# Starting the wide attention's first six units eleven steps sooner

### Which function is being tuned?

```python
x = layernorm(x + L0_attn(x))        # 16 heads of 16, causal
x = layernorm(x + L0_xattn(x, ctx))  # softmax of a normalised similarity
x = layernorm(x + L0_ffn(x))         # quantised x, ternary weights, 256 -> 1024 -> 256
#   g = silu(xq @ sign(Wg).T); u = xq @ sign(Wu).T; (g * u) @ sign(Wd).T
x = layernorm(x + L1_attn(x))        # "wide": 4 groups x 4 query heads of 128, causal, + positions
#   q = x @ wq + bq + pe; k, v = x @ wkv + bkv; softmax(q k / sqrt(128)) v @ wo
x = layernorm(x + L1_xattn(x, ctx))  # 16 heads of 16, causal
x = layernorm(x + L1_ffn(x))         # 16 experts, top 4, and a shared one
```

### What was edited?

Three constants are changed. The first six projections stand two steps sooner (80 to 85 in place of 82 to 87). Unit 0 stands at step 87 in place of 98, and with it units 1 to 5, their transposes and value products, the split of the output weights, and the output projections of batches 0 and 1 (steps 96 and 99 in place of 107 and 110). The second six projections, units 6 to 11 and the end of the stream (step 132) stay at their steps: SECOND_AT and DELAY of the first group, which are counted from WIDE_FROM, grow by eleven.

```diff
         FIRST_STEP = -13
-        WIDE_AT = 67 + SH
-        WIDE_FROM = 83 + SH
+        WIDE_AT = 65 + SH
+        WIDE_FROM = 72 + SH
         WIDE_READY = 89 + SH
-        STEPS_END = {0: WIDE_FROM + 34 if stop > 3 else WIDE_READY, 4: (B - 1) * UN + 23 + SH}
+        STEPS_END = {0: WIDE_READY + 28 if stop > 3 else WIDE_READY, 4: (B - 1) * UN + 23 + SH}
```

### Where does the old version spend its time?

The page is one execution under the profiler, slowest core; times in us unless marked ns, Lnnn a source line. Parts: engine busy times, 40 slices in busy tenths (PEclk is TensorE's granted clock), DMA queues, the critical chain, the costliest instruction groups (busy, mean ns, idle before and its releaser), DMA issues. The chain is left out here.

```text
span 794.1 us, 12779 instructions
## 1 busy us (share of the span) xinstructions
PE 670.3 (84%) x4418; PEld 531.6 (67%) x4454; DVE 445.7 (56%) x971; ACT 279.7 (35%) x639; POOL 190.8 (24%) x226
## 2 busy tenths in 40 slices
PE   6579897675688999998998998488988699999993
PEld 5346554454366889887887887255555588888882
DVE  1243576667766554654653564333562367777777
ACT  3023644743415351550460442012344422222220
POOL 4011001211102340540450432111210123343421
PEclk9579998798799999999999999655998989999997
DMA  6996700000000100110110001863530001111101
GB/s 195 209 302 165 180 16 1 8 27 1 0 1 1 28 17 28 38 35 1 37 39 0 1 2 47 211 142 80 121 81 3 0 10 51 40 59 40 40 20 53
DMA packets 36892, 46.23 MB, mean 58 GB/s; under 512 B 4336, under 2 KB 28784, under 8 KB 36848
## 3 DMA queue, kind: packets, MB, share of 16 engines
q1 hardware_dynamic: 36336, 45.52, 21.5%
q10 hardware_dynamic: 512, 0.13, 0.1%
HBM read 31.81 MB, written 13.63 MB: 57 GB/s over the span
## 5 line engine op out<-in xcount | busy, mean ns | idle before, releaser
L1547 DVE TENSOR_REDUCE nmx<-pS 128x4 f32<-128x1024 f32 (+1 forms) x48 | 58.7, 1224 | 110.0 <-PE pS L520 109.9
L1278 ACT ACTIVATE pbuf<-pTO 128x1024 f32<-128x1024 f32 x48 | 49.1, 1023 | 110.5 <-PE pTO L540 110.4
L1121 POOL TENSOR_TENSOR pbuf<-pbuf,rinv 128x512 f32<-128x512 f32 x48 | 49.9, 1040 | 150.2 <-DVE rinv L1590 150.2
L1268 ACT ACTIVATE pbuf<-pS,nmax 128x128 f32<-128x128 f32 (+1 forms) x128 | 52.3, 417 | 92.5 <-DVE nmax L1584 92.4
L1127 POOL TENSOR_TENSOR rstd<-veps,mhalf 128x2 f32<-128x2 f32 x24 | 16.7, 697 | 209.7 <-DVE veps L1612 209.7
L1385 ACT ACTIVATE sg<-pS 128x512 f32<-128x512 f32 x34 | 20.3, 597 | 103.6 <-PE pTO L733 52.2
L920 PEld LDWEIGHTS pG<-wr,hid 128*128 128x128 f32 x408 | 53.3, 191 | 5.0 <-issue 2.5
L1960 DVE SCALAR_TENSOR_TENSOR X<-pG,cwe,X 128x256 f32<-128x256 f32 x136 | 56.2, 476 | 0.0
L920 PE MATMUL pG<-wr,hid 128*128 128x256 f32 x408 | 54.4, 283 | 2.2 <-DVE X L1960 2.2
L873 PE MATMUL pG<-stk,qr 128*128 128x512 f32 x192 | 51.5, 407 | 5.3 <-DVE prT L1763 3.2
L733 PE MATMUL pS<-XTr,wr 128*128 128x512 f32 x204 | 54.2, 402 | 0.0
(11 more groups left out here) (200 smaller groups left out, 1419.1 us busy)
## 6 DMA issues: line engine op xcount, KB each, us to landing
stk<-qk_stacks SPq DMA_DIRECT2D x64, 192.0 KB, 4.6
wqkv<-in_wexp SPq DMA_DIRECT2D x17, 384.0 KB, 3.0
qk_stacks<-kr SPq DMA_DIRECT2D x8, 512.0 KB, 4.6
qk_stacks<-qr SPq DMA_DIRECT2D x8, 512.0 KB, 4.1
ww<-in_wwide SPq DMA_DIRECT2D x8, 512.0 KB, 3.6
qk_stacks<-kr SPq DMA_DIRECT2D x8, 256.0 KB, 3.3
qk_stacks<-qr SPq DMA_DIRECT2D x8, 256.0 KB, 2.6
X<-in_x SPq DMA_DIRECT2D x4, 256.0 KB, 2.8
```

The lines of the kernel that those rows point to most:

```text
L1121: pool.tensor_tensor(v, v, rinv[:, u % N_P, 0:n].unsqueeze(2).broadcast_to(list(v.shape)), ALU.mult).then_inc(normed.sem, 1)
L1268: e = act.activation(dst[:, h, :], src[:, h, :], ACT.Exp, bias=nmax[:, u % N_P, h:h + 1], accum_out=rsum[:, u % N_P, h:h + 1])
L1278: act.activation(pexp[:, n % N_E, :, :], pTT[:, :, :], ACT.Exp).then_inc(n_exp.sem, 1)
L1547: dve.reduce_max(dst, pSS[:, :, :].rearrange("p e (h k) -> p e h k", h=4 if kind == "first" else 2), AX.X, negate=True).then_inc(n_max.sem, 1)
```

### How long did it take before?

| what | before |
|---|---|
| median of 3 runs | 798.35 us |
| profiled execution | 796.11 us |
| its span on the core | 794.1 us |
| TensorE (PE) busy | 670.3 us, 84% |
| VectorE (DVE) busy | 445.7 us, 56% |
| ScalarE (ACT) busy | 279.7 us, 35% |
| GpSimd (POOL) busy | 190.8 us, 24% |
| granted TensorE clock, mean | 0.911 |

### What was expected?

TensorE was taken to bound the place, with only its idle time and clock able to change; 3 us gained from filling, 4 us lost to the bare chain and 1 us to table switches gave 800.5 us, range 791 to 809 us.

### Did it help?

The kernel now needs 2.1% more time.

The changed kernel took 815.75 us (median of 4 runs, 812.34 to 817.41), the kernel before, in the same comparison, 801.16 us (median of 4). The quotient of the two medians is 1.0182; the ratio estimated from the runs in the chip's faster state alone is 1.0213 with a 95% interval of 1.0159 to 1.0267. So the changed kernel is slower, and whether by more than 2% stays open. The profiled execution took 817.41 us, its span is 815.4 us where before's is 794.1.

A forecast was written before the change was run, and what follows sets the result against it.

The forecast's parts named there:

- the worst case: Bare chain lowers the clock, second six projections take twice their time, 7 us of table loads stand in path: 816 us.
- the sign: Whole kernel: slower, by a summed loss of 2 us.
- the gain: Batch 3's feed-forward: moved units fill half of TensorE's 5.45 us idle time, 3 us gained.
- the loss that it counted highest: Norm chain behind the last down product: left nearly bare by the moved units, 4 us lost.
- the switches of ScalarE's tables: Batch 3's feed-forward: Silu alternating with exponentials, some five more loads, 6.4 us, mostly hidden, 1 us lost.
- Filled idle time: TensorE from 223 us to the last down product's end: units fill half of 5.45 us idle, 3 us gained.
- The bare chain: Behind the last down product: 8 to 9 us, some 6 us idle where 2.1 stood, 4 us lost.
- units 6 to 8 lose the output projections: Units 6 to 8: lose the output projections as filling; no time given.

### Why was the prediction wrong?

The forecast was 800.5 us, a loss of 2 us, with 816 us as the worst case and a chance of 0.05 for anything slower by over 2%. Measured were 815.75 us. It had the sign and the stretch, but not the size, and the sign owes something to luck: of the terms of its sum, the gain did not come, and the loss that it counted highest turned out small. The stretch that changed is the one from batch 1's norm statistics to group 1's first projection: 91.64 us before, 107.76 us after, 16.12 us more.

**The step that failed: the switches of ScalarE's tables.** The prediction took five more loads, 6.4 us, found them mostly hidden, since ScalarE was busy only 8.74 of 29.2 us there, and put 1 us down. They are the largest single cause. There are eight more loads, 10.3 us at 1.28 us, of which seven stand in the feed-forward and one in the chain behind it, where it cost nothing. With batch 3's four Silu replaced by Identity, ahead of which the trace has no load, and nothing else changed, the stage fell from 107.76 to 98.31 us: the switches cost 9.45 us of the 16.12. The same replacement in the kernel before left the stage at 91.61 us, so it is not the function itself. The share 8.74 of 29.2 was read before the move, without the six units' exponentials and copies; with them and the loads ScalarE is busy 24.05 of 28.01 us and shows no wait from 247.35 to 270.3 us. Its queue has, step by step, a Silu on which the hidden product and a gate product's bank depend, and an exponential on which the bank of the score two units on depends. Each waits for the other's loads, and TensorE waits 2.03 and 3.40 us where it does not wait without the switches.

The page "ScalarE: Activation LUTs" of the Trainium skill, section "Table sets: the hidden batching unit", gives the rule to do all activations of one table set before switching. The runs agree: with unit 0 four steps sooner instead of eleven, behind the last Silu, the loads were as many as before and the stage took 90.96 us. The same page of the Trainium skill, section "What ACT_TABLE_LOAD costs", counts 2.66 us for a switch, a load of 1283 ns and a drain of 1380 ns. The trace agrees on the load (1.28 us) but not on the sum: the last row of unit 0's exponentials ends at 248.85 us, the load begins at 248.87 and the Silu at 250.16, so 1.3 us lie between them.

**Filled idle time, 3 us gained: it did not come.** The prediction let the units fill half of TensorE's idle time in the feed-forward. With the switches gone TensorE was idle 4.96 us of the 31.17 us from the first gate product to the last down product's end, where before it was idle 2.22 us of 15.53 us: 2.74 us more, where the forecast was half of 5.45 us (counted from 223 us on) less. Two waits make up 4.09 us of it: 2.34 us of a score for unit 0's exponentials, and 1.75 us ahead of the last down product, where before it was 0.74 us. In-order queues filled some gaps and made others.

**The bare chain, 4 us lost: right as a mechanism, too large in size.** It was estimated at 8 to 9 us with 6 of idle; it is 6.93 us with 3.43 of idle, against 2.09 us of idle in the 12.44 us before, so 1.34 us lost. To it come two things. The prediction named that units 6 to 8 lose the output projections that stood between their scores, and gave no time for it: one score now waits 1.35 us for an exponential where it waited 0.30. And the clock, which it left to the worst case: behind the chain's wait of 2.88 us the first 24 of the second projections' products took 7.28 us, where six of them at full clock take 1.52. The place of the units alone, with no switch among the Silu and with the projections unmoved, cost 6.54 us in a kernel with the units ten steps sooner; with the projections sooner too it was 6.67 us. How these 6.67 us are shared is read from traces and was not run apart: by TensorE's rows 4.45 us more are idle (2.74 in the feed-forward, 1.34 in the chain, the rest ahead of and behind them) and 2.22 us more are busy on the same work.

**The clock.** In the stage TensorE is busy 80.95 us after and 74.81 us before, with the same work. From the first gate product to the end of the last down product the granted clock is 0.92 and behind the chain 0.93, where before it was 1.00, the full 2.4 GHz, in both. It was lower after waits, though not after each: four transposes took 1.09 us behind the wait of 3.40 us and 0.60 us five microseconds ahead of it, while with Identity the 2.34 us left the grant at 1.00. So the switches cost through idle time and again through the clock: of their 9.45 us, 5.53 are idle time and 3.92 are longer busy time.

**The projections two steps sooner** were given no time of their own. Alone they cost 4.65 us of the stage: 1.85 us of idle time, as the values' projection left a wait that it used to fill, and 2.80 us of longer busy time, as projections came while the clock was still at its lower level (the first six products took 2.90 in place of 1.53 us). Beside the moved units, with Identity, they and one step of the units cost 0.13 us (98.31 against 98.18).

The worst case of 816 us came true in its number and partly in its way: the loads did stand in the path, for 9.45 us rather than 7, and the clock did fall, but for the second six projections only in part: the first 24 products took 7.28 us, about 1.2 us more than at full clock by the row of six, and not twice their time. So the agreement of the two numbers is chance.

### What carries over to other kernels?

Before work is moved beside other work, add its busy time on every engine to what is there, in the order of that engine's queue, and count the table switches that the interleaving makes: a share of 8.74 in 29.2 us said nothing of a stretch that became 24.05 in 28.01. An exponential between two Silu costs two loads of 1.28 us; placing the units behind the last Silu had none of the additional loads, and the stage took 90.96 us against 91.64. Work that fills a latency chain is not free to leave: what it fills in its new place has to be more than what it leaves empty.

### What did the runs show that was not expected?

The whole time of the kernel before lay between 793.72 and 812.75 us in 25 runs on one chip, and the 95% intervals of the ratios reach some 0.6% to either side, so smaller differences were not to be told by it. Yet the stage came out at 91.64 and 91.61 us in two kernels that differ only in batch 3's function. It has scatter of its own, though: a part of it with the same work took between 31.73 and 32.43 us in five kernels. Most of the scatter lies elsewhere: the stage begins between 201.49 and 210.46 us in the eight traces, behind instructions that are the same in all, and from its end to the end of the kernel it takes 495.0 to 499.6 us. The first 179 us of that agree to 0.2 us in the eight traces, so the stage leaves nothing behind it at once; the differences come later. They are largest in the four kernels with the units ten or eleven steps sooner (499.2 to 499.6 us), and whether that is more than scatter stays open. A change that acts in one stage is better judged by that stage's length.

A part that cost 4.65 us alone (the projections two steps sooner) cost no more than 0.13 us beside another (the units). Costs of parts did not add up.
